# Routed experts: 36 of 64 candidate sums, joined expert numbers, and key pairs written by ScalarE

**Trace summary.** How to read it: one execution, slowest core, us unless ns; L and a number is a source line. 1 busy time by engine, 2 the same in 40 slices (tenths; PEclk the granted TensorE clock), 3 DMA queues, 4 the chain that set the end, 5 groups by cost and what they waited for, 6 DMA issues and landing times. The chain is left out here.

```text
span 3456.9 us, 74963 instructions
## 1 busy us (share of the span) xinstructions
PE 3181.5 (92%) x29442; PEld 2229.4 (64%) x29442; DVE 2959.9 (86%) x9044; ACT 1623.6 (47%) x2224; POOL 676.6 (20%) x353
## 2 busy tenths in 40 slices
PE   7998799999999988799999999997789999999997
PEld 7886587878788867333333333334567878787876
DVE  5758899999999996788888888864799999999996
ACT  4534444444444434346665665664344444444431
POOL 0000233333333330200000000000033333333333
PEclk9999999999999999799999999999899999999999
DMA  4224000000000005641212121005100000000000
GB/s 156 77 69 148 7 15 20 11 11 20 11 20 11 17 8 162 162 68 33 40 29 51 36 37 29 8 6 159 52 7 20 11 20 11 11 20 11 20 8 16
DMA packets 130870, 140.56 MB, mean 41 GB/s; under 512 B 29975, under 2 KB 115927, under 8 KB 130519
## 3 DMA queue, kind: packets, MB, share of 16 engines
q1 hardware_dynamic: 120918, 126.72, 14.0%
q10 hardware_dynamic: 9600, 9.05, 0.9%
HBM read 84.75 MB, written 50.59 MB: 39 GB/s over the span
## 5 line engine op out<-in xcount | busy, mean ns | idle before, releaser
L485 PE MATMUL f_p_route<-f_x_w,f_y_hot 128*128 128x64 f16 x8192 | 901.6, 194 | 87.3 <-DVE f_weighted L757 76.1
L509 PE MATMUL f_p_out<-kout_in,f_hidden 128*128 128x256 f16 x6144 | 854.5, 274 | 17.9 <-POOL f_hidden L403 16.6
L403 POOL TENSOR_TENSOR f_hidden<-f_weighted,f_hidden 128x1024 f16<-128x1024 f32 x256 | 612.6, 2393 | 1275.3 <-DVE f_x_w L747 1271.1
L498 PE MATMUL f_p_hid<-f_xtc,kin_in 128*128 128x256 f16 x6144 | 855.1, 273 | 5.9 <-ACT f_hidden L594 5.8
L2055 DVE TENSOR_REDUCE at_part_max<-at_p_ring 128x1 f32<-128x512 f32 (+3 forms) x1280 | 706.0, 604 | 113.1 <-PE at_p_ring L1934 74.9
L485 PEld LDWEIGHTS f_p_route<-f_x_w,f_y_hot 128*128 128x128 f16 x8192 | 692.6, 98 | 137.3 <-issue 102.1
L509 PEld LDWEIGHTS f_p_out<-kout_in,f_hidden 128*128 128x128 f16 x6144 | 601.4, 98 | 196.7 <-issue 118.6
L498 PEld LDWEIGHTS f_p_hid<-f_xtc,kin_in 128*128 128x128 f16 x6144 | 602.0, 98 | 79.7 <-issue 9.9
L599 ACT CAST f_hidden<-f_weighted 128x1024 f16<-128x1024 f32 x256 | 343.4, 1342 | 595.1 <-DVE f_weighted L757 595.1
L594 ACT ACTIVATE f_hidden<-f_p_hid 128x512 f32<-128x512 f32 x512 | 301.4, 596 | 429.5 <-PE f_p_hid L498 428.9
L1934 PE MATMUL at_p_ring<-at_k,at_q 96*128 96x512 bf16 (+3 forms) x1280 | 416.0, 362 | 39.9 <-DVE at_m_rest L2072 15.5
(11 more groups left out here) (270 smaller groups left out, 3561.8 us busy)
## 6 DMA issues: line engine op xcount, KB each, us to landing
at_q<-qk SPq DMA_DIRECT2D x42, 256.0 KB, 4.5
at_k<-qk SPq DMA_DIRECT2D x42, 256.0 KB, 4.3
x<-f_ln_y SPq DMA_DIRECT2D x32, 256.0 KB, 2.8
xt<-f_ln_xt SPq DMA_DIRECT2D x32, 256.0 KB, 3.6
f_xt_in<-xt SPq DMA_DIRECT2D x32, 256.0 KB, 2.8
f_xres<-x SPq DMA_DIRECT2D x32, 256.0 KB, 2.7
qk<-ap_parts_q SPq DMA_DIRECT2D x16, 384.0 KB, 3.9
qk<-ap_parts_k SPq DMA_DIRECT2D x16, 384.0 KB, 5.0
```

Source lines behind the costliest of these rows:

```text
L403: nc.gpsimd.tensor_tensor(lo, weighted[s % WR], hi, ALU.subtract).then_inc(lo_ready, 1)
L485: last = nc.tensor.matmul(p_route[:, t, :], y_hot[:, s % HR, t // PAIR, :, t % PAIR], x_w[:, s % HR, half, t // PAIR, :, t % PAIR], start= ...
L498: last = nc.tensor.matmul(p_hid[g % 2][:, xp % 2, :], kin_t[:, a, dh, xp * P:(xp + 1) * P], xt[slot][:, b, dh, :], start=i % 6 == 0, stop= ...
L509: last = nc.tensor.matmul(p_out[:, u, :], parts[slot][:, xp, u * P:(u + 1) * P, a], kout[:, b, xp, :], start=g == 0 and i == 0, stop=xp == ...
```

**Old kernel.**

| What | us |
|---|---|
| median of the runs | 3457.99 |
| the profiled execution's own time | 3458.76 |
| its span in the profile | 3456.9 |
| TensorE busy over the span | 3181.5 (92%) |
| VectorE busy | 2959.9 (86%) |
| ScalarE busy | 1623.6 (47%) |
| GpSimd busy | 676.6 (20%) |
| 400 us inside the first routed part (800 to 1200): TensorE, VectorE, ScalarE busy | 385.68, 385.79, 174.03 |
| the same length inside the second (2800 to 3200) | 385.93, 387.38, 175.48 |

**Reference program.**

```python
sim = jnp.einsum('pbnhd,hkpd->pbnhk', q, keys)      # 2 sides, 8 heads, 64 keys a side
s, i = jax.lax.top_k(sim, k)                        # k = 8 of 64 on each side, in falling order
sx, sy = (s[0], s[1])
ix, iy = (i[0], i[1])
all_scores = (sx[..., :, None] + sy[..., None, :]).reshape(b, n, h, k * k)   # 64 sums a head
all_idx = (ix[..., :, None] * nk + iy[..., None, :]).reshape(b, n, h, k * k) # nk = 64
scores, pk = jax.lax.top_k(all_scores, k)           # the best 8 of the 64 sums
idx = jnp.take_along_axis(all_idx, pk, axis=-1)     # expert numbers, 0 to 4095
o = jnp.einsum('bnd,bnhkd->bnhk', inputs, key_in[idx])
o = jax.nn.gelu(o, approximate=False) * jax.nn.softmax(scores, axis=-1)
return jnp.einsum('bnhk,bnhkd->bnd', o, key_out[idx])
```

**Modification.** Each head's two lists of eight fall. With a and b counted from 0, a sum (a, b) has at least (a + 1)(b + 1) - 1 sums that are no smaller, so a pair with b of 4 or more can be among the best eight only where a is 0. The kernel now writes 36 sums a head, 8 by 4 and an edge of 4, and takes the best eight and their positions among those. The position's code for the second side changes with it, and so does the table (`rank_iota`) that it is compared with. ScalarE writes every key index twice in a row as f16, in step 3. VectorE multiplies the one-hots of both sides with these in one product, in place of two products with the u16 indices. After the picked keys are summed, now into f16, both are joined to one expert number (key x 64 + key), which a shift and a mask part again; one copy writes both halves to `picks`.

```diff
-        cand = sb("cand", [P, 2, NH, TOPK, TOPK])
-        picked = cand[:]. ... .bitcast(F16). ... "p (s g a k) -> p s g a k", s=2, g=2 * NH, a=TOPK)
+        sums = sb("sums", [P, 2 * NH * TOPK * TOPK])
+        cand = sums[:, 0:2 * NH * CELLS].rearrange("p (g n) -> p g n", n=CELLS)      # CELLS = 8 * 4 + 4 = 36
+        picked = sums[:].bitcast(F16).rearrange("p (s g a k) -> p s g a k", s=2, g=2 * NH, a=TOPK)
...
+        key = rank[:].rearrange("p s g k -> p s (g k)").bitcast(F16)
+        key_pair = sb("key_pair", [P, 2 * 2 * HK, PAIR], F16)
+        expert = best_at
+        place = sb("place", [P, 2, 2 * HK], U16)
...
+            def pair_keys(c):                                                        # ScalarE
+                act.wait_ge(sim_used, ONE + 2 * c + 2)
+                nc.scalar.copy(key_pair[:], top_key[:].rearrange("p s u h k -> p (s u h k)").unsqueeze(2).to_broadcast(
+                    [P, 2 * 2 * HK, PAIR])).then_inc(keys_paired, 1)
...
                     round_weighted(c, slot, s)
+                    if s == PAIR_AT and nxt:                                         # PAIR_AT = 3
+                        pair_keys(c + 1)
...
             def candidates(c, chain):                                                # VectorE
-                for u in range(2):
-                    a = top[:, 0, u, :, :].unsqueeze(3).to_broadcast([P, NH, TOPK, TOPK])
-                    b = top[:, 1, u, :, :].unsqueeze(2).to_broadcast([P, NH, TOPK, TOPK])
-                    last = nc.vector.tensor_tensor(cand[:, u, :, :, :], a, b, ALU.add)
+                a, b = (top[:, side, :, :, :].rearrange("p u h k -> p (u h) k") for side in range(2))
+                block = [P, 2 * NH, TOPK, WIDE]                                      # WIDE = 4
+                nc.vector.tensor_tensor(cand[:, :, 0:EDGE].rearrange("p g (a b) -> p g a b", b=WIDE), a.unsqueeze(3).to_broadcast(block),
+                                        b[:, :, 0:WIDE].unsqueeze(2).to_broadcast(block), ALU.add)
+                chain.link(nc.vector.tensor_tensor(cand[:, :, EDGE:CELLS], a[:, :, 0:1].to_broadcast([P, 2 * NH, WIDE]),
+                                                   b[:, :, WIDE:TOPK], ALU.add))
...
-                        last = nc.vector.max(best[:, u, h, :], cand[:, u, h, :, :].rearrange("p a b -> p (a b)"))
+                        last = nc.vector.max(best[:, u, h, :], cand[:, u * NH + h, :])
...
-                                               cand[:, u, h, :, :].rearrange("p a b -> p (a b)"))
+                    last = nc.vector.max_index(best_at[:, o:o + TOPK], best[:, u, h, :], cand[:, u * NH + h, :])
...
-                nc.vector.tensor_single_scalar(r[:, 0, :], best_at[:], 3, ALU.logical_shift_right)
-                chain.link(nc.vector.tensor_single_scalar(r[:, 1, :], best_at[:], TOPK - 1, ALU.bitwise_and))
+                nc.vector.tensor_scalar(r[:, 0, :], best_at[:], 2, TOPK - 1, ALU.logical_shift_right, ALU.bitwise_and)
+                chain.link(nc.vector.tensor_single_scalar(r[:, 1, :], best_at[:], EDGE + WIDE - 1, ALU.bitwise_and))
...
-                dve.wait_ge(sim_used, ONE + 2 * c + 2)
-                for side in range(2):
-                    keys_of = top_key[:, side, ...].unsqueeze(3).to_broadcast([P, 2 * NH, TOPK, TOPK])
-                    last = nc.vector.tensor_tensor(picked[:, side, ...], picked[:, side, ...], keys_of, ALU.mult)
-                chain.link(last)
+                dve.wait_ge(keys_paired, ONE + c + 1)
+                pairs = picked.rearrange("p s g a (k w) -> p (s g a) k w", w=PAIR)
+                keys_of = key_pair[:].unsqueeze(2).to_broadcast([P, 2 * 2 * HK, TOPK // PAIR, PAIR])
+                chain.link(nc.vector.tensor_tensor(pairs, pairs, keys_of, ALU.mult))
...
-                chain.link(nc.vector.tensor_copy(key_u[:], key[:, 0, :]))
-                nc.vector.tensor_single_scalar(key_half[:], key_u[:], 1, ALU.logical_shift_right)
-                chain.link(nc.vector.tensor_scalar(key_bit[:], key_u[:], 1, 6, ALU.bitwise_and, ALU.logical_shift_left))
+                chain.link(nc.vector.scalar_tensor_tensor(expert[:], key[:, 0, :], float(NK), key[:, 1, :], ALU.mult, ALU.add))
+                nc.vector.tensor_single_scalar(place[:, 0, :], expert[:], 7, ALU.logical_shift_right)
+                chain.link(nc.vector.tensor_single_scalar(place[:, 1, :], expert[:], P - 1, ALU.bitwise_and))
...
-                nc.vector.tensor_copy(picks[:, 0, :], key_half[:])
-                nc.vector.tensor_tensor(picks[:, 1, :], key_bit[:], key[:, 1, :], ALU.add)
+                nc.vector.tensor_copy(picks[:, 0:2, :], place[:])
```

More of the change, by code:

```diff
@@ L59 @@
 HK = NH * TOPK
+WIDE = TOPK // 2
+EDGE = TOPK * WIDE
+CELLS = EDGE + WIDE
 BN_EPS = 1e-5
@@ L65 @@
 HR, WR = 2, 2
-XT_AT, EXP_AT, TURN_AT = 0, 2, 6
+XT_AT, EXP_AT, PAIR_AT, TURN_AT = 0, 2, 3, 6
 SCORE_STEPS = 4
@@ L307, in routed_experts @@
         top_key = sb("top_key", [P, 2, 2, NH, TOPK], U16)
-        cand = sb("cand", [P, 2, NH, TOPK, TOPK])
-        picked = cand[:].rearrange("p u h a b -> p (u h a b)").bitcast(F16).rearrange(
-            "p (s g a k) -> p s g a k", s=2, g=2 * NH, a=TOPK)
+        sums = sb("sums", [P, 2 * NH * TOPK * TOPK])
+        cand = sums[:, 0:2 * NH * CELLS].rearrange("p (g n) -> p g n", n=CELLS)
+        picked = sums[:].bitcast(F16).rearrange("p (s g a k) -> p s g a k", s=2, g=2 * NH, a=TOPK)
         best = sb("best", [P, 2, NH, TOPK])
@@ L323, in routed_experts @@
         shares = [sb(f"shares{b}", [P, NS, 2, PS], F16) for b in range(2)]
-        rank_iota = sb("rank_iota", [P, TOPK, TOPK], U16)
+        rank_iota = sb("rank_iota", [P, 2, TOPK, TOPK], U16)
         y_iota = sb("y_iota", [P, P, PAIR], F16)
@@ L343, in routed_experts @@
         sim_ready, sim_copied, sim_used = sem(tag + "sim_ready"), sem(tag + "sim_copied"), sem(tag + "sim_used")
-        best_ready, exp_ready = sem(tag + "best_ready"), sem(tag + "exp_ready")
+        best_ready, exp_ready, keys_paired = sem(tag + "best_ready"), sem(tag + "exp_ready"), sem(tag + "keys_paired")
         picks_ready, picks_turned, picks_copied = sem(tag + "picks_ready"), sem(tag + "picks_turned"), sem(tag + "picks_copied")
@@ L386, in _ @@
         def _(pool):
-            nc.gpsimd.iota(rank_iota[:], pattern=[[1, TOPK], [0, TOPK]], base=0, channel_multiplier=0,
+            nc.gpsimd.iota(rank_iota[:, 0, :, :], pattern=[[1, TOPK], [0, TOPK]], base=0, channel_multiplier=0,
                            allow_small_or_imprecise_dtypes=True).then_inc(iota_ready, 1)
+            for first, code in ((0, 0), (WIDE, EDGE)):
+                nc.gpsimd.iota(rank_iota[:, 1, first:first + WIDE, :], pattern=[[1, WIDE], [0, TOPK]], base=code, channel_multiplier=0,
+                               allow_small_or_imprecise_dtypes=True).then_inc(iota_ready, 1)
             nc.gpsimd.iota(y_iota[:], pattern=[[1, P], [0, PAIR]], base=0, channel_multiplier=0,
@@ L635, in _ @@
             exponent(0)
+            pair_keys(0)
             copy_scores(1, 0)
@@ L686, in best_keys @@
                     o = (u * NH + h) * TOPK
-                    last = nc.vector.max_index(best_at[:, o:o + TOPK], best[:, u, h, :],
-                                               cand[:, u, h, :, :].rearrange("p a b -> p (a b)"))
+                    last = nc.vector.max_index(best_at[:, o:o + TOPK], best[:, u, h, :], cand[:, u * NH + h, :])
                 return last
@@ L692, in ranks @@
                 r = rank[:].rearrange("p s g k -> p s (g k)")
-                nc.vector.tensor_single_scalar(r[:, 0, :], best_at[:], 3, ALU.logical_shift_right)
-                chain.link(nc.vector.tensor_single_scalar(r[:, 1, :], best_at[:], TOPK - 1, ALU.bitwise_and))
-                iota = rank_iota[:].unsqueeze(1).to_broadcast([P, 2 * NH, TOPK, TOPK])
+                nc.vector.tensor_scalar(r[:, 0, :], best_at[:], 2, TOPK - 1, ALU.logical_shift_right, ALU.bitwise_and)
+                chain.link(nc.vector.tensor_single_scalar(r[:, 1, :], best_at[:], EDGE + WIDE - 1, ALU.bitwise_and))
                 for side in range(2):
+                    iota = rank_iota[:, side, :, :].unsqueeze(1).to_broadcast([P, 2 * NH, TOPK, TOPK])
                     last = nc.vector.tensor_tensor(picked[:, side, :, :, :], iota, rank[:, side, :, :].unsqueeze(2).to_broadcast([P, 2 * NH, TOPK, TOPK]),
@@ L700, in ranks @@
                 chain.link(last)
-                dve.wait_ge(sim_used, ONE + 2 * c + 2)
-                for side in range(2):
-                    keys_of = top_key[:, side, :, :, :].rearrange("p u h k -> p (u h) k").unsqueeze(3).to_broadcast([P, 2 * NH, TOPK, TOPK])
-                    last = nc.vector.tensor_tensor(picked[:, side, :, :, :], picked[:, side, :, :, :], keys_of, ALU.mult)
-                chain.link(last)
+                dve.wait_ge(keys_paired, ONE + c + 1)
+                pairs = picked.rearrange("p s g a (k w) -> p (s g a) k w", w=PAIR)
```

(17 more changed lines are left out.)

**Predicted.** VectorE was taken to set the pace in its longest steps, with TensorE's busy 57.66 us a chunk then the bound. 44 us from 30 chunks plus 2.5 us per opening: 3458 - 49 is 3409 us, between 3388 and 3434.

**Effect.** New time over old: 0.9833, so faster.

With the change the kernel takes 3401.22 us, the median of four runs (3398.75 to 3402.41); beside them the kernel before took 3459.46 us (3457.66 to 3461.89). The ratio is 0.9833, with a 95% interval of 0.9821 to 0.9844: 58 us less. The profiled execution took 3402.41 us, with a span of 3400.6 us.

A forecast was written before the change was run, and what follows sets the result against it.

The forecast's parts named there:

- TensorE caps the gain: In a chunk: TensorE becomes the bound, at most 2.05 us can be gained, half of what VectorE sheds turns into waiting.
- TensorE's own 57.66 us do not shrink: TensorE's busy time in a chunk of 59.71 us stays, so at most 2.05 us a chunk can be gained.
- What VectorE sheds: VectorE's work per chunk falls by 2.8 us, in the long steps and ahead of the picks.
- The product: Two VectorE products of 1222 ns become one of 2048 elements, priced at 1234 ns: 1.2 us a chunk.
- The sums, maxima and searches: On VectorE per chunk: sums save some 0.5 us; maxima and searches over 36 elements, not 64, save 0.9 us.
- The idle that stays: Some idle stays in a chunk around the picks and the uneven steps, taken as 0.6 us.
- the 1.45 us a chunk: Gain left for each of the 30 chunks chosen inside the loops, 44 us.
- The openings: The two openings, where VectorE was said to work alone, give some 2.5 us each.
- the failed step: The claim that VectorE works alone in the two openings, giving some 2.5 us each.
- The copy on ScalarE: ScalarE's new copy costs about 0.6 us, like a gelu of 512 columns, and should fit into ScalarE's waits.
- The way to slower through it: Copy delays gelu and rounding TensorE needs, paired product no faster: 32 times 0.6 us on top, 3477 us; slower 0.04.

**Why the prediction was right, and which of its sizes were off.**

**The main cause.** A routed part goes through its 16 chunks in eight steps each: TensorE spreads the weights out by one-hot products (`route`), then VectorE multiplies them into the hidden values (`weigh`). VectorE set the pace in the long steps, and the change takes 2.60 us of its work out of each chunk of 59.71 us, most of it in the longest one, which holds the key products (9.80 us before, 8.39 after). Of this 1.94 us arrive in the chunk read. The first and the last `weigh` of the two routed parts (start, length, engine, line, what; idle before it), before and then after:

```profile
...
367.14 1.22 DVE L757 TENSOR_TENSOR f_weighted<-f_hidden,f_p_route 128x1024 f32<-128x1024 f32 x1
1297.73 1.22 DVE L757 TENSOR_TENSOR f_weighted<-f_hidden,f_p_route 128x1024 f32<-128x1024 f32 x1 [2.61 <-PE f_p_route L485]
2493.70 1.22 DVE L757 TENSOR_TENSOR f_weighted<-f_hidden,f_p_route 128x1024 f32<-128x1024 f32 x1
3424.62 1.22 DVE L757 TENSOR_TENSOR f_weighted<-f_hidden,f_p_route 128x1024 f32<-128x1024 f32 x1 [2.61 <-PE f_p_route L485]
...
369.07 1.20 DVE L768 TENSOR_TENSOR f_weighted<-f_hidden,f_p_route 128x1024 f32<-128x1024 f32 x1
1272.13 1.22 DVE L768 TENSOR_TENSOR f_weighted<-f_hidden,f_p_route 128x1024 f32<-128x1024 f32 x1 [2.61 <-PE f_p_route L490]
2467.83 1.21 DVE L768 TENSOR_TENSOR f_weighted<-f_hidden,f_p_route 128x1024 f32<-128x1024 f32 x1
3368.36 1.22 DVE L768 TENSOR_TENSOR f_weighted<-f_hidden,f_p_route 128x1024 f32<-128x1024 f32 x1 [2.61 <-PE f_p_route L490]
...
```

The first part took 930.6 us before and 903.1 after, the second 930.9 and 900.5: 57.9 us together. That is all of the gain, which is 58 us between the medians and 56.3 between the spans of these two executions. With all 64 sums put back and the rest of the change kept, the kernel took 3419.3 us: the single product over paired keys and the joined numbers alone give 40 us, and VectorE's 1.35 us less a chunk came through in full there. The 36 sums bring the remaining 18 us, though VectorE sheds nearly as much by them (1.25 us a chunk). The forecast, 3409 us between 3388 and 3434, had this mechanism and the size within 8 us.

**TensorE caps the gain: right in kind.** The prediction held that TensorE would take over and half of VectorE's saving turn into waiting. It was a quarter, 0.66 of 2.60 us a chunk. With half of the score products left out, TensorE had 3.08 us less a chunk and the chunk fell by 0.79 us more, to 56.98 us. That is the pace of the changed VectorE work by itself, so TensorE holds back some 0.8 us a chunk.

**"TensorE's own 57.66 us do not shrink" was wrong as a floor.** The prediction took TensorE's busy time in a chunk as the least that the chunk can last. With one more VectorE addition left out, the chunk came to 57.46 us with 57.30 us of TensorE busy, and the kernel to 3386.5 us, 15 us below the changed one. The same matmuls were busy 57.11 us there and 57.63 in the changed kernel, as means of 24 chunks, so a TensorE busy share of 97% (before) or 99.8% (after) still held time that isn't work. The cap is in the hand-over between steps: `weigh` waits for its step's `route`, and in the short step 3, which holds the first half of the position searches (5.45 us of VectorE's work), TensorE isn't done yet. In the chunk read VectorE waits 0.67 us there, just ahead of the step with the key products. With the two old products back and the 36 sums kept, the same wait was 0.60 us; 1.50 us shed gave 0.90 us a chunk, and 3432.1 us.

**What VectorE sheds was sized well.** The forecast had 2.8 us of VectorE's work a chunk, and 2.60 us were measured. The product gave 2 x 1222 - 1225 ns = 1.22 us, as priced. The sums, maxima and searches gave 2.60 - 1.35 = 1.25 us, for 1.4 forecast, as the run with all 64 sums put back shows.

**The idle that stays was too large.** The prediction left 0.6 us of TensorE idle in a chunk, and 57.77 - 57.64 = 0.13 us shows. The picked keys, which TensorE turns in step 6, now come 0.2 us late for it, not 0.9. So the 1.45 us a chunk that were forecast should have been 1.94, which is 30 x 0.49 = 15 us too little.

**The openings gave nothing, where 2.5 us each were forecast.** An opening is the start of a routed part, where the first chunk's experts are chosen ahead of the loop. In the first routed part, ScalarE's last copy of scores ahead of the gelus starts at 327.40 us before and 329.31 us after, and the first `weigh` at 367.14 and 369.07 us: 39.74 and 39.76 us later. In the second it is 39.75 us (2453.95 to 2493.70) and 39.76 us (2428.07 to 2467.83). The timelines of the kernel after, VectorE and then ScalarE (start, length, engine, line, what; idle before it), show a reason for part of it:

```profile
...
345.60 1.29 DVE L711 TENSOR_TENSOR f_sums<-f_rank_iota,f_rank 128x1024 f16<-128x1024 uint16 x2
353.89 1.22 DVE L717 TENSOR_TENSOR f_sums<-f_sums,f_key_pair 128x2048 f16<-128x2048 f16 x1 [6.99 <-ACT f_key_pair L588]
...
```

```profile
...
351.06 0.60 ACT L604 ACTIVATE f_hidden<-f_p_hid 128x512 f32<-128x512 f32 x1 [0.71 <-PE f_p_hid L503]
351.68 1.28 ACT L584 ACT_TABLE_LOAD   x1
352.97 0.31 ACT L584 ACTIVATE f_expo<-f_expo 128x128 f32<-128x128 f32 x1
353.19 0.60 ACT L588 CAST f_key_pair<-f_top_key 128x512 f16<-128x512 uint16 x1
...
```

In the opening, the pair copy stands behind all gelus and the exponent, and VectorE waits 6.99 us for it. The wait costs nothing: before, VectorE finished the picks at 352.3 us and, after the next chunk's maxima, sat 3.28 us until ScalarE had copied them, behind the next chunk's scores from TensorE. That wait is 0.49 us now, in the rows of before and then after:

```profile
...
359.04 0.29 DVE L729 SCALAR_TENSOR_TENSOR f_shares<-f_p_picks,f_shares 128x128 f16<-128x128 f32 x1 [3.28 <-ACT f_shares L587]
...
360.95 0.29 DVE L740 SCALAR_TENSOR_TENSOR f_shares<-f_p_picks,f_shares 128x128 f16<-128x128 f32 x1 [0.49 <-ACT f_shares L597]
...
```

So TensorE and ScalarE set the opening in both kernels; that VectorE works alone there was the failed step.

**The copy on ScalarE was free in the loop.** ScalarE's copy of the keys into pairs takes 0.61 us, where 0.6 was forecast, and the waits of VectorE's product for it, 14.4 us over the whole span, are those of the two openings (6.99 and 7.42 us). The way to slower through it didn't come about: the kernel with the copy and the full sums gained 1.34 of the 1.35 us a chunk that VectorE shed. The 15 us too little in the loops and the 5 us too much in the openings go against each other: 49 us were forecast, and 58 came. That the total came within 8 us is in part luck.

**What to carry to other kernels.**

Where two engines hand work to each other step by step, compare them step by step: a saving in a long step counted in full here as long as the other engine kept up (1.34 of 1.35 us), and a saving ahead of a wait for the other engine is lost up to that wait. When both are over 95% busy, don't take the other's busy time as a floor; take work off each in turn and see which chunk lengths come out. A saving at an opening is worth nothing as long as another engine's chain sets it.

**What was not expected of the hardware.**

The recorded length of a short VectorE instruction was not its cost here. The unchanged searches for the key indices, in steps 1 and 2, have a mean of 241 ns in the kernel before and 220 ns after, yet their steps last 7.09 and 7.09 us before, 7.12 and 7.10 us after. Likewise the first of the additions that fold the picked keys together is recorded with 1.05 us, but leaving it out took only 0.74 us off its step (7.80 us from `weigh` to `weigh`, for 8.54): the fold that was left is then recorded with 0.73 us, where it had 0.43. What makes the first of a row of folds longer was not tried. The distance between the same two instructions of the other kernel is the figure to use.
